# Mixed whole and half tiles at the end of a top-2 mixture-of-experts kernel, with byte-addressed weights

**Profiler page.** The page is one execution under the profiler, slowest core; times in us unless marked ns, Lnnn a source line. Parts: engine busy times, 40 slices in busy tenths (PEclk is TensorE's granted clock), DMA queues, the critical chain, the costliest instruction groups (busy, mean ns, idle before and its releaser), DMA issues.

```text
span 1614.9 us, 49503 instructions
## 1 busy us (share of the span) xinstructions
PE 1514.9 (94%) x14247; PEld 1331.7 (82%) x14247; DVE 1066.4 (66%) x3740; ACT 983.3 (61%) x2144; POOL 864.8 (54%) x803
## 2 busy tenths in 40 slices
PE   2239999999999999999999999999999999999996
PEld 1128888888888888888888888888888888888885
DVE  6887667676666676677676666776776766444332
ACT  4456666666666666666666666666666666445552
POOL 2544655555556656555555566566555554533333
PEclk9999999999999999999999999999999999999998
DMA  8834556665557566566565576566655655633442
GB/s 322 263 97 106 107 112 110 102 115 107 102 113 118 113 112 118 103 111 109 108 108 105 110 115 119 109 118 102 116 105 106 113 95 94 132 52 49 54 55 27
DMA packets 341764, 178.88 MB, mean 111 GB/s; under 512 B 252880, under 2 KB 331152, under 8 KB 341392
## 3 DMA queue, kind: packets, MB, share of 16 engines
q1 hardware_dynamic: 279856, 88.79, 29.0%
q0 software_dynamic: 51168, 70.16, 25.3%
q10 hardware_dynamic: 10496, 16.78, 3.0%
HBM read 35.96 MB, written 89.61 MB: 78 GB/s over the span
## 4 chain that ended last, share of the span: by engine, by line
PE 92%; DVE 4%; DMA 1%; issue 1%; ACT 1%; ACTq 0%; POOLq 0%; POOL 0%; DVEq 0%; SPq 0%
PE psy L1010 44%; PE ps L900 44%; PE psa L900 2%; DVE w_all L583 1%; PE psl L900 1%; DMA xin<-in_x 1%; DMA w_all<-in_L_ffn_W 0%; ACT xta L510 0%; PE psy L979 0%; PE pss L942 0%; PE pss L937 0%; DVE amax L885 0%; ACT rec L494 0%; ACTq L470 0%; PE pss L914 0%
## 5 line engine op out<-in xcount | busy, mean ns | idle before, releaser
L443 POOL DMA_INDIRECT out<-res,tok x270 | 442.1, 1637 | 563.8 <-DVE res L846 489.8
L900 PE MATMUL ps<-xt,w_all 128*128 128x256 f16 x6480 | 734.2, 274 | 3.3 <-ACT h L541 3.1
L1010 PE MATMUL psy<-w_all,hidden 128*128 x6480 | 729.4, 273 | 1.1 <-DVE res L836 1.1
L900 PEld LDWEIGHTS ps<-xt,w_all 128*128 x6480 | 635.7, 98 | 80.2 <-issue 4.2
L1010 PEld LDWEIGHTS psy<-w_all,hidden 128*128 128x128 f16 x6480 | 632.9, 98 | 75.5 <-issue 1.3
L862 DVE SCALAR_TENSOR_TENSOR hidden<-h,hidden 128x512 f16<-128x512 f32 x540 | 349.8, 689 | 411.6 <-ACT hidden L554 410.4
L541 ACT ACTIVATE h<-ps,b_col 128x256 f32<-128x256 f32 x1080 | 429.3, 473 | 227.2 <-PE ps L900 166.4
L422 POOL DMA_INDIRECT records<-rec,dest x256 | 269.7, 1054 | 113.3 <-issue 72.6
L554 ACT ACTIVATE hidden<-h 128x512 f16<-128x512 f32 x540 | 313.0, 640 | 0.0
L514 ACT ACTIVATE shift<-amax,gb_col 128x1 f32<-128x1 f32 x128 | 37.6, 294 | 184.5 <-DVE amax L885 182.2
L414 POOL TENSOR_SCALAR var_eps<-mv 128x1 f32<-128x1 f32 x128 | 118.8, 928 | 55.2 <-DVE mv L594 55.0
(11 more groups left out here) (120 smaller groups left out, 711.1 us busy)
## 6 DMA issues: line engine op xcount, KB each, us to landing
xin<-in_x SPq DMA_DIRECT2D x64, 256.0 KB, 3.5
out<-xin SPq DMA_DIRECT2D x128, 128.0 KB, 2.4
w_all<-in_L_ffn_W ACTq DMA_DIRECT2D x14, 1024.0 KB, 8.5
out<-res,tok POOLq DMA_INDIRECT x270
records<-rec,dest POOLq DMA_INDIRECT x256, 2.7
records<-pad_rec SPq DMA_DIRECT2D x18, 132.5 KB, 7.1
xt<-records SPq DMA_TRANSPOSE x135, 4.1
meta<-records SPq DMA_DIRECT2D x135, 9.0 KB, 3.3
```

The source lines that it names most:

```text
L443: pool.indirect_dma_start(out=out, out_offset=bass.IndirectOffsetOnAxis(ap=tok[:, st.slot(off, 8), h:h + 1], axis=0), in_=res[:, slot, h, ...
L900: ins = pe.matmul(psum, a, b, start=n == 0, stop=n == len(parts) - 1)
L1010: ins = pe.matmul(psy[:, h, :], hidden[:, slot, k, c * SLOTS + h * P:c * SLOTS + (h + 1) * P], w, start=c == 0 and n == 0 and h == 0, stop ...
```

**Starting point.**

| what | us |
|---|---|
| median of 3 runs | 1616.15 (1615.24 to 1616.64) |
| the profiled execution's own time | 1616.79 |
| its span in the profile | 1614.9 |
| TensorE matmul busy | 1514.9 (94%) |
| VectorE busy | 1066.4 (66%) |
| ScalarE busy | 983.3 (61%) |
| GpSimd busy | 864.8 (54%) |

**Task.**

```python
# 128 graphs x 128 nodes x 256 features
x = x + gnn(layernorm(x))                 # max over nodes of relu(adj @ x + ...)
xf = layernorm(x).reshape(16384, 256)
topk_p, topk_i = top_k(softmax(xf @ Wr + br), 2)          # 8 experts
w_k = where(position_in_expert < 5120, topk_p / sum, 0), normalised again
h = gelu(expert_in @ W1[e] + b1[e])       # 256 -> 1024, for each expert
y = h @ W2[e] + b2[e]                     # 1024 -> 256
out[token] += y * w_norm                  # 32768 token-expert pairs in all
```

**Change tried.** Only 121 tiles are whole (256 rows, one expert). The rest of the list is 21 half tiles of 128 rows, taken two at a time as tiles 121 to 130, with a last half alone as tile 131; so there are 132 steps of the expert network in place of 135. In a paired tile each half has its own expert. Its up part is done for each half by itself (96 matmuls with 128 moving columns in place of 48 with 256), the down part has 48 matmuls as before with the weights of each half's expert, and the lone half has 48 up and 24 down. Loads, gelu and bias are split by half, and the second half's indirect add waits for the first to land. The weights are declared as bytes, so that an address is one register addition. Whole-tile listing stops at tile 121, and a list of halves is made at the end.

```diff
-NF = TOKENS * K // SLOTS + E - 1
+WHOLE = TOKENS * K // SLOTS - (E - 1)
+HALVES = 3 * (E - 1)
+NF = WHOLE + (HALVES + 1) // 2
+NT = WHOLE + HALVES
...
-        w_all = sb("w_all", [P, E, 4, DC * DFF], F16)
+        w_bytes = sb("w_bytes", [P, 2 * E * 4 * DC * DFF], U8)
+        w_all = w_bytes[:].bitcast(F16).rearrange("p (e k c) -> p e k c", e=E, k=4)
...
+        def parts_of(tile):
+
+            if tile < WHOLE:
+                return [(0, slice(0, SLOTS))]
+            return [(h, slice(h * P, (h + 1) * P)) for h in range(len(places(tile)))]
...
-                    for h in range(2):
+                    for h in range(halves_of(st.t - off)):
+                        if st.t - off >= WHOLE and h == 1:
+                            wait_alone(pool, added[slot], st.val(off, 2, 32, 16))
                         pool.indirect_dma_start(
...
                         for c in (2 * q, 2 * q + 1):
-                            act.activation(h32[:, q % 2, c % 2 * SLOTS:(c % 2 + 1) * SLOTS],
-                                           ps1[q][:, c % 2 * SLOTS:(c % 2 + 1) * SLOTS], ACT.Gelu,
-                                           bias=b1_col[:, bass.DynSlice(e * FC + c, 1)],
-                                           scale=1 / (XS * WS)).then_inc(gelu_done, 1)
+                            for h, cols in parts:
+                                cols = slice(c % 2 * SLOTS + cols.start, c % 2 * SLOTS + cols.stop)
+                                ins = act.activation(h32[:, q % 2, cols], ps1[q][:, cols], ACT.Gelu,
+                                                     bias=b1_col[:, bass.DynSlice(e[h] * FC + c, 1)],
+                                                     scale=1 / (XS * WS))
+                            ins.then_inc(gelu_done, 1)
...
+            def w_block(e, k, col, n):
+
+                return w_bytes[:, bass.DynSlice(e * (8 * DC * DFF) + 2 * (k * DC * DFF + col), 2 * n)].bitcast(F16)
...
-                        parts = []
-                        for dc in range(DC):
-                            xh, xl = (xt[:, slot, 2 * k + dc, :] for k in range(2))
-                            wh, wl = (w_cols[:, bass.DynSlice(e_up * (4 * DC * DFF) + (k * DC * DFF + dc * DFF + c * P), P)]
-                                      for k in range(2))
-                            parts += [(wh, xh), (wh, xl), (wl, xh)]
-                        products(ps1[c // 2][:, c % 2 * SLOTS:(c % 2 + 1) * SLOTS], parts).then_inc(h_psum, 1)
+                        for h, cols in parts_of(st.t - off):
+                            parts = []
+                            for dc in range(DC):
+                                xh, xl = (xt[:, slot, 2 * k + dc, cols] for k in range(2))
+                                wh, wl = (w_block(e_up[h], k, dc * DFF + c * P, P)
+                                          for k in range(2))
+                                parts += [(wh, xh), (wh, xl), (wl, xh)]
+                            ins = products(ps1[c // 2][:, c % 2 * SLOTS + cols.start:c % 2 * SLOTS + cols.stop], parts)
+                        ins.then_inc(h_psum, 1)
...
-                        for n, (k, w) in enumerate(((0, wh), (1, wh), (0, wl))):
-                            for h in range(2):
+                        for n, (k, kw) in enumerate(((0, 0), (1, 0), (0, 1))):
+                            for h in range(halves):
                                 ins = pe.matmul(psy[:, h, :],
-                                                hidden[:, slot, k, c * SLOTS + h * P:c * SLOTS + (h + 1) * P], w,
+                                                hidden[:, slot, k, c * SLOTS + h * P:c * SLOTS + (h + 1) * P],
+                                                mats[h % len(mats)][kw],
```

More of the change, by code:

```diff
@@ L30 @@
 from concourse import mybir
-F32, F16, I32, U16 = mybir.dt.float32, mybir.dt.float16, mybir.dt.int32, mybir.dt.uint16
+F32, F16, I32, U16, U8 = (mybir.dt.float32, mybir.dt.float16, mybir.dt.int32, mybir.dt.uint16,
+                          mybir.dt.uint8)
 ALU = mybir.AluOpType
@@ L57 @@
 DEFAULT = (E - 1) * 128 + EMPTY_TILE - (E - 1) * RTILES
+HALF_BITS = 8
+HALF_DEFAULT = (E - 1) * 256 + 2 * EMPTY_TILE - (E - 1) * 2 * RTILES
 XS, WS, HS = 2.0**11, 2.0**8, 2.0**6
@@ L135, in build @@
         onesf = sb("onesf", [E, E], F32)
-        iota_i = sb("iota_i", [P, 1 + NF], I32)
+        iota_i = sb("iota_i", [P, 1 + NT], I32)
         rank = sb("rank", [P, E], F32)
         region_row = sb("region_row", [P, E], F32)
-        entry_no = sb("entry_no", [E, NF], F32)
+        entry_no = sb("entry_no", [E, NT], F32)
         entry_base = sb("entry_base", [E, 1], F32)
+        half_base = sb("half_base", [E, 1], F32)
         tok_no = sb("tok_no", [P, GROUP], F32)
@@ L159, in build @@
         ev = sb("ev", [E, 7], F32)
[L160 to L165, removed]
+        ev_a = sb("ev_a", [E, NT], F32)
+        ev_b = sb("ev_b", [E, NT], F32)
+        entries = sb("entries", [E, NT], F16)
+        entry_t = sb("entry_t", [1, NT], I32)
+        expert_t = sb("expert_t", [1, NT], I32)
+        rowtile_t = sb("rowtile_t", [1, NT], I32)
         count_t = sb("count_t", [1, E], I32)
@@ L177, in build @@
         ps_first = pss[0:E, 176:177]
-        ps_list = pss[0:1, 192:192 + NF]
+        ps_list = pss[0:1, 192:192 + NT]
         const_in = sem("const_in")
@@ L273, in w_raw_half, with places, halves_of, landed @@
             return w_raw(k // 2)[:, k % 2 * half:(k % 2 + 1) * half]
-        def load_expert(eng, st, off):
-            return eng.value_load(table(expert_t, st, off), min_val=0, max_val=E - 1)
+        def places(tile):
+            if tile < WHOLE:
+                return [tile]
+            return [i for i in (2 * tile - WHOLE, 2 * tile - WHOLE + 1) if i < NT]
+        def parts_of(tile):
+            if tile < WHOLE:
+                return [(0, slice(0, SLOTS))]
+            return [(h, slice(h * P, (h + 1) * P)) for h in range(len(places(tile)))]
+        def halves_of(tile):
+            return 2 if tile < WHOLE else len(places(tile))
+        def landed(tile):
+            return 16 * sum(len(places(i)) for i in range(tile % 4, tile + 1, 4))
+        def load_experts(eng, tile):
+            return [eng.value_load(expert_t[0:1, i:i + 1], min_val=0, max_val=E - 1) for i in places(tile)]
         def wait_alone(eng, semaphore, value):
@@ L348, in body @@
                         if g == NG:
-                            sp.wait_ge(pads_out, 16 * 2 * E)
+                            sp.wait_ge(pads_out, 16 * E)
                             sp.wait_ge(empty_out, 32)
@@ L358, in body @@
                         sp.wait_ge(meta_done, st.val(off, plus=-3))
-                    q = sp.value_load(table(rowtile_t, st, off), min_val=0, max_val=EMPTY_TILE)
                     slot = st.slot(off, 4)
[L361 to L365, removed]
+                    rows = SLOTS if tile < WHOLE else P
+                    n = EMPTY_TILE * SLOTS // rows
+                    for (h, cols), i in zip(parts_of(tile), places(tile)):
+                        q = sp.value_load(rowtile_t[0:1, i:i + 1], min_val=0, max_val=n)
+                        src = records.bitcast(F16).rearrange("(n t) c -> n t c", t=rows)[bass.DynSlice(q, 1)]
+                        sp.dma_start_transpose(xt[:, slot, :, cols],
+                                               src.rearrange("n t c -> (n t) c")[:, 0:2 * D]).then_inc(xt_in[slot], 16)
+                        src = records.rearrange("(n h p) c -> n p h c", h=rows // P, p=P)[bass.DynSlice(q, 1)]
+                        src = src.rearrange("n p h c -> p (n h) c")[:, :, COL_W:ROW]
+                        sp.dma_start(meta[:, slot, h:h + rows // P], src).then_inc(meta_in[slot], 16)
                 if st.t == GRAPHS + 2:
@@ L370, in body @@
                         n = sp.value_load(count_t[0:1, e:e + 1], min_val=0, max_val=TOKENS)
-                        for h in range(2):
-                            dst = records[bass.DynSlice(n + (e * REGION + h * P), P), :]
-                            sp.dma_start(dst, pad_rec[:, h, :]).then_inc(pads_out, 16)
+                        dst = records[bass.DynSlice(n + e * REGION, P), :]
+                        sp.dma_start(dst, pad_rec[:, 0, :]).then_inc(pads_out, 16)
             steps(body)
             for k in range(2):
-                sp.wait_ge(added[k], 32 * ((NF + 1 - k) // 2))
+                sp.wait_ge(added[k], 16 * sum(halves_of(i) for i in range(k, NF, 2)))
         @block.gpsimd
@@ L531, in body @@
                 if st.at(off, NF):
-                    e = load_expert(act, st, off)
+                    parts = parts_of(st.t - off)
+                    e = load_experts(act, st.t - off)
                     par = st.slot(off, 2)
@@ L619, in _ @@
             dve.tensor_scalar(region_row[:], iota_i[:, 1:1 + E], float(REGION), None, ALU.mult)
-            dve.tensor_copy(entry_no[:], iota_i[0:E, 1:1 + NF])
+            dve.tensor_copy(entry_no[:], iota_i[0:E, 1:1 + NT])
```

(109 more changed lines are left out.)

11 lines of the change are left out of this document (5 added, 6 removed).

**Predicted.** The prediction took TensorE to bound the kernel's end: -15.7 us from down parts and -4.1 us from up parts, with no change at the tail, sum to -19.8, so 1616.15 becomes 1596 us, range 1584 to 1611.

**Outcome.** Change in run time: -0.41%.

| | before | after |
|---|---|---|
| median of 6 runs, us | 1615.78 (1614.70 to 1616.64) | 1609.39 (1608.15 to 1610.16) |
| ratio, 95% interval | | 0.9959 (0.9949 to 0.9969) |
| the profiled execution's own time, us | 1616.79 | 1609.35 |
| its span, us | 1614.9 | 1607.6 |
| TensorE matmul busy, us | 1514.9 | 1502.6 |

A forecast was written before the change was run, and what follows sets the result against it.

The forecast's parts named there:

- TensorE bounds the end, with 5.24 us for a part and no gap: End of the kernel: TensorE is the limit, each up or down part taking 5.24 us from start to start without gap.
- Three down parts less, -15.7 us: TensorE's down parts up to the last whole one: 131 in place of 134 at 5.24 us, 15.7 us less.
- Ten and a half paired up parts at 6.6 us, -4.1 us: TensorE's up parts: 10.5 paired ones at an estimated 6.6 us, 69.3 us, replace 14 whole ones of 73.4 us.
- One addition for an address helps in paired tiles and gives nothing in whole ones: TensorE's weight addresses: one addition each helps paired up parts; whole tiles gain nothing, since the array is the limit.
- The array itself moves two halves of 128 columns as fast as one of 256: Paired up part on TensorE: as many columns in 96 matmuls, so 5.24 us at the column rate alone.
- Gelu in twice as many pieces fits in the step, and lists and loads don't stall TensorE: Paired tiles: split gelu fits the step of almost 12 us; list and loads, two steps ahead, should not stall TensorE.
- Serial adds on GpSimd fit in a step, and the tail doesn't change: GpSimd: two serial adds take 7 to 10 us, under one step; last add starts about 10 us after, no tail change.
- The way to the other side: Paired tiles: 8.7 us up parts, serial adds delaying down parts 0.5 us in ten tiles, about 1623 us; slower chance 0.07.

**Why the direction was right and two thirds of the gain did not come.**

The main cause of the measured outcome: the change takes 15.7 us of down parts out of TensorE's row, and gives 7.2 us back in the up parts of the paired tiles, because TensorE's sequencer has 64 weight addresses to make there, one every 112.5 ns, and is slower at that than the array is at its 96 matmuls. A paired up part takes 7.8 us, and with the same matmuls on weights at fixed places 5.36 us; that run took 1587.11 us, against 1609.39 us for the change and 1615.78 us for the kernel before.

- **TensorE bounds the end, with 5.24 us for a part and no gap.** Right: in the profile after its chain is still 91% TensorE.
- **Three down parts less, -15.7 us.** Right; the paired down parts add 0.35 us, with distances up to 5.37 us.
- **Ten and a half paired up parts at 6.6 us, -4.1 us.** This is the step that failed. They took 7.73 us on average (77.3 us for ten) and 3.34 us for the lone half, +7.2 us. The term is wrong by 11.3 us, nearly all of the 12.5 us by which the spans' difference of 7.3 us missed the forecast 19.8. The pace of 32 addresses in 4.1 us was taken as an upper bound, with the array behind it as its cause, and 6.6 us was put between that bound and the array's rate, resting on no row. The pace was the sequencer's own. In a whole tile's up part an address made by an operation of 46 ns comes every 124.3 ns, and with an addition of 32 ns every 112.5 ns, while the matmuls stay at 109 ns. 64 addresses at 112.5 ns are 7.2 us, and the delays at each twelfth matmul and at the end of the part make it 7.8. The bound of 8.2 us was nearer than the estimate, and it was no bound for the operation that it was read from: with addresses of 46 ns the paired up part took 8.57 us.
- **One addition for an address helps in paired tiles and gives nothing in whole ones.** Right on both sides. In the kernel before alone it changed nothing (ratio 0.9998, 0.9988 to 1.0007). With 16-bit addresses, each made by the operation of 46 ns, the changed kernel took 1620.01 us, 3.7 us more than the kernel before: the addition is worth 10.6 us there, more than the whole gain of the change. Paired down parts rely on it too (up to 5.7 us in place of 5.3).
- **The array itself moves two halves of 128 columns as fast as one of 256.** Right within 0.12 us: 96 matmuls of 128 columns, each with its weight load, took 5.36 us at fixed addresses, and 48 of 256 columns 5.24 us with one expert for both halves. The fixed addresses give 55.8 ns a matmul, at a granted clock of 1.00. The Trainium skill, "TensorE: Matmul & The Clock Gate", section "Back-to-back issue gap", puts a sustained stream of weight loads and matmuls of 128 columns at about 81 ns each; this run has such a stream at 55.8 ns, and the measurement decides. The changed kernel's 7.8 us for 96 (81 ns) would look like that figure, but goes away when the addresses do. The same page, section "Wait — 56ns, not 53.3ns?", has 55 to 56 ns, with which the trace agrees.
- **Gelu in twice as many pieces fits in the step, and lists and loads don't stall TensorE.** Right: TensorE shows no wait for ScalarE or a load in the paired tiles.
- **Serial adds on GpSimd fit in a step, and the tail doesn't change.** Right on the step, where two adds in series take 9.0 us of 13. The tail came out near, partly by luck: 19.4 us from the end of the last but one down part to the end of the span, against 18.7 us, +0.7. Two effects nearly cancel there: a half tile at the end is shorter, and the adds in series are 3.0 us longer. The last add starts 11.8 us after the end of the last full down part, where about 10 us was forecast. With the second halves added to a tensor of their own and without their wait, the span was 1604.6 us in place of 1607.6, with TensorE unchanged.
- **The way to the other side (paired up parts of 8.7 us, and adds that hold back the down parts, 1623 us).** It did not come with the change, since the addition is cheap. With 16-bit addresses the up part was 8.57 us and the time 1620.01 us. No run showed adds that hold back TensorE.

The first two paired up parts take 0.45 us less than the other eight. By the trace the sequencer enters them with a longer lead: from the first address to the first matmul it is 0.51 and 0.55 us, and 0.10 to 0.13 us in the other eight, so that some 20 matmuls follow at the array's rate before the addresses hold them back. They come after down parts of whole tiles, which have 16 addresses and not 32; no run tried that link. Open is what delays each twelfth matmul, and what takes the other 80 ns of the 112.5 ns from one address to the next, of which the addition is 32.

**What to carry to other kernels.**

When a change halves the size of matmuls with computed addresses, count the addresses that TensorE's sequencer has to make, times their distance in the trace, beside the array's columns: here 64 times 112.5 ns against 5.24 us. First ask whose pace that distance is. Where it stays the same with one matmul between two addresses or two (124 ns in the up part of the kernel before), it is the sequencer's own; where it is a multiple of the matmuls' distance (219 and 436 ns in its down part, for two and four matmuls of 109 ns), the sequencer waits for the array. An optimisation that is worth nothing where the array is the limit (here, a cheaper address) can be worth more than the whole change where the sequencer is. Adds that must land one after the other cost nothing here while their step was longer than they are (9.0 us in 13), and 3.0 us at the end of the kernel.

**What the runs showed of the hardware.**

- Matmuls of 128 columns, each with its own 128x128 f16 weight load, follow one another at 55.8 ns when no address is computed, at the 2.4 GHz level (granted clock 1.00). The weight loads, 98 ns each in the trace, are hidden: 96 such pairs take only 0.12 us more than 48 matmuls of 256 columns.
- A register addition takes 32 ns on TensorE's sequencer and a fused register operation 46 ns, but where the array doesn't hold it up an address comes only every 112.5 and 124.3 ns. That distance belongs to the address and not to the weight loads and matmuls between: with one pair between two addresses or two it is the same, and at the start of a whole down part of the kernel before, two addresses with four pairs between them are 138 ns apart. What fills the 80 ns beside the operation is open.
- Where the sequencer sets the pace, as in paired up parts, 14 ns more in each of 64 address operations made the part 0.75 us longer (8.57 in place of 7.82 us); in whole tiles, where the array does, the same 14 ns changed nothing (5.24 us).
- An indirect add of 128 rows of 1 KB takes 4.48 us from its start to the start of the next that waits for it to land: 1.54 us on GpSimd and 2.94 us of waiting.
